# Attention tile 7: eight heads of all blocks first, transposes among the other exponentials, output projection over four banks

**Profiler page.** The page is one execution under the profiler, slowest core; times in us unless marked ns, Lnnn a source line. Parts: engine busy times, 40 slices in busy tenths (PEclk is TensorE's granted clock), DMA queues, the critical chain, the costliest instruction groups (busy, mean ns, idle before and its releaser), DMA issues.

```text
span 660.7 us, 11346 instructions
## 1 busy us (share of the span) xinstructions
PE 608.6 (92%) x3650; PEld 374.0 (57%) x3650; DVE 506.6 (77%) x1023; ACT 410.5 (62%) x1122; POOL 253.8 (38%) x296
## 2 busy tenths in 40 slices
PE   6796998999999989999996978999999999899996
PEld 4554777677677775767765654444444444344442
DVE  3856459679698696886956956899888996886986
ACT  2565278686796776967868545655645554499700
POOL 5762856867669577586635500000000000000110
PEclk9999899999999999999998899999999999999999
DMA  8702313333522533217236123110111023359657
GB/s 296 290 0 54 126 49 119 90 81 128 129 94 109 120 127 98 61 64 156 93 147 176 66 43 143 64 65 8 57 63 63 0 96 128 128 218 299 120 105 183
DMA packets 35681, 73.61 MB, mean 111 GB/s; under 512 B 20131, under 2 KB 21155, under 8 KB 30384
## 3 DMA queue, kind: packets, MB, share of 16 engines
q1 hardware_dynamic: 34448, 65.42, 30.2%
q0 software_dynamic: 1184, 7.61, 6.1%
HBM read 45.83 MB, written 22.55 MB: 103 GB/s over the span
## 4 chain that ended last, share of the span: by engine, by line
PE 46%; DVE 23%; ACT 16%; issue 7%; DMA 5%; POOL 1%; DVEq 0%; SPq 0%; ACTq 0%
PE ps L1566 17%; ACT pr L637 9%; PE ps L1291 7%; PE ps L1605 6%; PE ps L1404 3%; DVE nmx L909 3%; PE ps L1377 3%; DVE stats L868 2%; DMA out<-x1in 2%; PE ps L1348 2%; PE ps L1390 2%; DVE amax L972 2%; PE ps L1394 2%; DMA res<-WqT 2%; ACT dev L661 2%
## 5 line engine op out<-in xcount | busy, mean ns | idle before, releaser
L1566 PE MATMUL ps<-xqT,wguT 128*128 128x512 bf16 x704 | 154.9, 379 | 1.2 <-DVE xqT L1161 0.6
L637 ACT ACTIVATE pr<-ps,nmx 128x77 f32<-128x77 f32 x512 | 135.4, 364 | 32.6 <-DVE nmx L909 32.0
L1566 PEld LDWEIGHTS ps<-xqT,wguT 128*128 128x128 bf16 x704 | 67.4, 98 | 85.2 <-DVE hs L1187 4.0
L774 ACT ACTIVATE sg<-ps,sgu_x 128x512 f32<-128x512 f32 x88 | 60.5, 688 | 75.8 <-PE ps L1566 73.3
L1291 PE MATMUL ps<-xT,wq 128*128 128x512 f32 x384 | 98.5, 407 | 6.9 <-DVE xT L894 6.9
L1404 PE MATMUL ps<-wo,oT 128*128 128x512 f32 x384 | 99.8, 407 | 3.8 <-DVE oT L940 2.0
L578 POOL DMA_DIRECT2D out<-x1in x7 | 6.8, 975 | 242.7 <-DVE x1in L1233 242.7
L1291 PEld LDWEIGHTS ps<-xT,wq 128*128 128x128 f32 x384 | 71.3, 192 | 28.2 <-DVE xT L894 5.2
L1404 PEld LDWEIGHTS ps<-wo,oT 128*128 128x128 f32 x384 | 70.3, 191 | 22.0 <-DVE oT L940 3.1
L531 POOL TENSOR_TENSOR pr<-pr,inv 128x512 f32<-128x512 f32 x64 | 67.4, 1053 | 5.0
L1605 PE MATMUL ps<-wdT,wguT 128*128 128x512 bf16 x308 | 67.2, 379 | 1.9 <-DVE wguT L1226 1.9
(11 more groups left out here) (134 smaller groups left out, 912.6 us busy)
## 6 DMA issues: line engine op xcount, KB each, us to landing
res<-x SPq DMA_DIRECT2D x8, 1024.0 KB, 5.6
out<-res SPq DMA_DIRECT2D x8, 1024.0 KB, 4.4
x1in<-out SPq DMA_DIRECT2D x8, 1024.0 KB, 4.9
xin<-x SPq DMA_DIRECT2D x7, 1024.0 KB, 6.4
out<-x1in POOLq DMA_DIRECT2D x7, 1024.0 KB, 8.1
stage<-w_gu SPq DMA_DIRECT2D x11, 512.0 KB, 3.8
h_dram<-hst SPq DMA_DIRECT2D x22, 256.0 KB, 2.0
hs<-h_dram SPq DMA_DIRECT2D x2, 2816.0 KB, 11.5
```

The costliest lines, as they stand in the source:

```text
L637: m = act.activation(pr[:, k, h * KEYS:(h + 1) * KEYS], src, ACT.Exp, bias=nmx[:, k, at:at + 1], scale=-1.0, **sums)
L774: done(act.activation(sg[:, n % 2, :], ps[:, 2 * GU_BANK[n], :], ACT.Silu, scale=sgu_x[:, it:it + 1]), "silu")
L1566: m = pe.matmul(ps[:, 2 * GU_BANK[n] + part, :], wguT[:, k, part * I + it * P:part * I + (it + 1) * P], xqT[:, par, k, :], start=(k == 0), ...
```

**Timings so far.**

| | before |
|---|---|
| time, median of 3 | 662.27 us (661.22 to 662.75) |
| the profiled execution: time, span | 662.41 us, 660.7 us |
| busy over the span: PE, DVE, ACT, POOL | 92%, 77%, 62%, 38% |
| first scores of tile 7 | at 346.68 us |
| second attention product of tile 7 | at 385.43 us |
| first gate matmul | at 408.12 us |
| PE, DVE, ACT busy from 346 to 408 | 48.7, 45.6, 38.2 us of 62 |

**Reference program.**

```python
qh, kh, vh = heads(layernorm(x) @ Wq.T + bq), heads(ctx @ Wk.T + bk), heads(ctx @ Wv.T + bv)
attn = softmax(qh @ kh.T * 32 ** -0.5)
x = x + merge(attn @ vh) @ Wo.T + bo
def quant(v, clip):                       # one scale for the whole tensor
    scale = sigmoid(clip) * max(abs(v)) / 127
    return clip_(round(v / scale), -128, 127) * scale
y = quant(layernorm(x), clip_x)
h = quant(silu(y @ q8(w_gate).T) * (y @ q8(w_up).T), clip_down)
x = x + h @ q8(w_down).T                  # q8: one scale for each row of a weight
```

**Patch.** Only tile 7 is handled anew (`ends(t)`). Its scores come as the first octet of all four blocks and then the second, over three pairs of banks. The first octet's transposes stand among the second octet's exponentials, with banks of their own, and the attention products write banks 4 and 5. The first two groups of tile 7's output projection are done for blocks 0 to 2 around the second product, and its four blocks lie in four banks (0, 1, 6, 7), so none waits for another's `x1`. The projection of tile 6, done during tile 7, alternates between two banks. Tile 0's second norm (`norm2_first`) goes from DVE to POOL, ahead of the last `w_round`. The orders on ACT and DVE are written out. Tiles 0 to 5 stay as they are.

```diff
+LAST_PAIRS = (2, 4, 6, 2, 4, 6, 4, 6)
+LAST_T_BANKS = (2, 3, 2, 3, 2, 3, 6, 7, 2, 3)
+LAST_O_BANKS = (0, 1, 6, 7)
...
-        def o_bank(t, k):
-            return ps[:, k % 2 if isinstance(t, int) and t == TILES - 1 else 1, :]
+            if ends(t):
+                return ps[:, LAST_O_BANKS[k], :]
+            return ps[:, 1 - k % 2 if isinstance(t, int) and t == TILES - 2 else 1, :]
...
@@ POOL @@
+            def norm2_first():
+                landed(pool, "ld_y0", 1)
+                after(pool, "ln2_keep", 0)
+                after(pool, "rstd_keep", 0)
+                for k in range(SUBS):
+                    row = x1in[:, 0, k, :]
+                    done(pool.tensor_scalar(row, row, mv2[:, 0, k, 0:1], rstd2[:, 0, k:k + 1], ALU.subtract, ALU.mult),
+                         "norm2")
...
@@ POOL, after w_round(t, 0) @@
+                if ends(t):
+                    ln2_(t - 1)
+                    norm2_first()
+                    w_round(t, 1)
+                    return
...
@@ ACT @@
+            def last_tile(t):
+                for k, hf in halves(t)[:-1]:
+                    exps(t, k, hf)
+                pT_copy0(t, 0)
+                exps(t, SUBS - 1, 1)
+                pT_copy0(t, 2)
+                pT_copy0(t, 4)
+                o_lead(t, 0)
+                o_lead(t, 1)
+                pT_copy0(t, 5)
+                pT_copy0(t, 7)
+                abs_dev(t - 1, 0, 0)
+                abs_dev(t - 1, 0, 1)
+                pT_copy0(t, 8)
+                pT_copy0(t, 9)
+                abs_dev(t - 1, 0, 2)
+                abs_dev(t - 1, 0, 3)
+                w_whole(t, 0)
+                o_lead(t, 2)
+                o_lead(t, 3)
+                w_whole(t, 1)
...
@@ DVE @@
+            def last_tile(t):
+                neg_max(t, 0, 0)
+                neg_max(t, 1, 0)
+                x1(t - 1, 0, 0)
+                neg_max(t, 2, 0)
+                inv_sum(t, 0, 0)
+                neg_max(t, 3, 0)
+                ln2_stats(t - 1, 0, 0)
+                inv_sum(t, 1, 0)
+                x1(t - 1, 0, 1)
+                neg_max(t, 0, 1)
+                inv_sum(t, 2, 0)
+                neg_max(t, 1, 1)
+                ln2_stats(t - 1, 0, 1)
+                inv_sum(t, 3, 0)
+                x1(t - 1, 0, 2)
+                inv_sum(t, 0, 1)
+                neg_max(t, 2, 1)
+                pT_copy1(t, 1)
+                neg_max(t, 3, 1)
+                inv_sum(t, 1, 1)
+                inv_sum(t, 2, 1)
+                pT_copy1(t, 3)
+                inv_sum(t, 3, 1)
+                x1(t - 1, 0, 3)
+                ln2_stats(t - 1, 0, 2)
+                ln2_stats(t - 1, 0, 3)
+                ln2_mean(t - 1)
+                o_trail(t, 0)
+                o_trail(t, 1)
+                w_max(t, 0, [0, 1])
+                pT_copy1(t, 6)
+                w_inv(t, 0)
+                for k in range(SUBS):
+                    ln2_max(t - 1, k)
+                ln2_run(t - 1)
+                w_max(t, 1, [0, 1])
+                w_inv(t, 1)
+                o_trail(t, 2)
+                o_trail(t, 3)
...
-                    if last and s == ("T", 0):
-                        norm2(0, 0, 1)
...
@@ PE @@
+            def o_last(k, groups):
+                after(pe, "o_trail", TILES - 1, max(groups))
+                if 0 in groups:
+                    if k < 2:
+                        after(pe, "x1", TILES - 2)
+                    else:
+                        after(pe, "pT_copy1" if LAST_T_BANKS.index(LAST_O_BANKS[k]) in COPY1 else "pT_copy0", TILES - 1)
+                o_blocks(TILES - 1, k, groups)
+
+            def last_tile(t):
+                scores(t, 1, 0, 0)
+                scores(t, 1, 1, 0)
+                o_proj(t - 1, 0)
+                scores(t, 1, 2, 0)
+                scores(t, 1, 3, 0)
+                o_proj(t - 1, 1)
+                scores(t, 1, 0, 1)
+                scores(t, 1, 1, 1)
+                o_proj(t - 1, 2)
+                scores(t, 1, 2, 1)
+                p_T(t, 0)
+                p_T(t, 1)
+                scores(t, 1, 3, 1)
+                o_proj(t - 1, 3, range(BEGUN))
+                p_T(t, 2)
+                p_T(t, 3)
+                o_blocks(t - 1, 3, range(BEGUN, KT))
+                p_T(t, 4)
+                attn(t, 1, 0)
+                for n in range(CHUNKS, CHUNKS + 3):
+                    p_T(t, n)
+                o_last(0, range(BEGUN))
+                p_T(t, 8)
+                p_T(t, 9)
+                o_last(1, range(BEGUN))
+                attn(t, 1, 1)
+                o_last(2, range(BEGUN))
+                for k in range(SUBS - 1):
+                    o_last(k, range(BEGUN, KT))
+                o_last(SUBS - 1, range(KT))
...
-            o_part(2)
-            o_part(3)
-            for k in range(2, SUBS):
-                o_proj(TILES - 1, k)
```

More of the change, by code:

```diff
@@ L273, in begins, with ends, by_octets @@
             return isinstance(t, int) and t == 0
+        def ends(t):
+            return isinstance(t, int) and t == TILES - 1
+        def by_octets(t):
+            return begins(t) or ends(t)
         def nth_half(t, k, hf):
-            return SUBS * hf + k if begins(t) else 2 * k + hf
+            return SUBS * hf + k if by_octets(t) else 2 * k + hf
         def halves(t):
-            return [(k, hf) for hf in range(2) for k in range(SUBS)] if begins(t) else \
+            return [(k, hf) for hf in range(2) for k in range(SUBS)] if by_octets(t) else \
                 [(k, hf) for k in range(SUBS) for hf in range(2)]
@@ L289, in x_bank, with t_bank, a_bank @@
             return ps[:, 2 if k == KT - 1 else 0, :]
-        def t_bank(n):
-            return ps[:, 2 + n % 4, :]
+        def t_bank(t, n):
+            return ps[:, LAST_T_BANKS[n] if ends(t) else 2 + n % 4, :]
+        def a_bank(t, g):
+            return (4 if ends(t) else 6) + g % 2
         def copy_of(n):
@@ L300, in s_bank @@
         def s_bank(t, k, hf):
+            if ends(t):
+                return LAST_PAIRS[nth_half(t, k, hf)]
             if begins(t) and hf:
@@ L649, in pT_copy0 @@
                     landed(act, "v_moved", V_MOVES)
-                done(act.activation(pT[:, n % CHUNKS, :], t_bank(n), ACT.Copy), "pT_copy0")
+                done(act.activation(pT[:, n % CHUNKS, :], t_bank(t, n), ACT.Copy), "pT_copy0")
             def abs_dev(t, par, k):
@@ L667, in o_lead, with tile @@
                     after(act, "o_proj", t - 1)
-                done(act.activation(oT[:, 0, g, :], ps[:, 6 + g % 2, :], ACT.Copy), "o_lead")
-            def tile(t, par, first, last):
+                done(act.activation(oT[:, 0, g, :], ps[:, a_bank(t, g), :], ACT.Copy), "o_lead")
+            def tile(t, par, first):
                 for k in range(SUBS):
-                    if not last and k in (0, SUBS - 1) and not first:
+                    if k in (0, SUBS - 1) and not first:
                         x_lead(t + 1, k)
@@ L675, in tile @@
                         exps(t, k, 0)
-                    if not last and 0 < k < SUBS - 1 and not first:
+                    if 0 < k < SUBS - 1 and not first:
                         x_lead(t + 1, k)
@@ L683, in tile @@
                 for s in SECOND_HALF:
-                    if s[0] == "Q" and not last:
+                    if s[0] == "Q":
                         q_lead(t + 1, s[1])
@@ L694, in tile @@
                         o_lead(t, 2 * s[1] + 1)
-                    ln2_step = (LN2_AT_LAST if last else LN2_AT).get(s, "") if not first else ""
+                    ln2_step = LN2_AT.get(s, "") if not first else ""
                     for k in range(SUBS):
@@ L721, in body @@
             def body(i, first, last):
-                tile(i * 2, 0, first, False)
-                tile(i * 2 + 1, 1, False, last)
+                tile(i * 2, 0, first)
+                if last:
+                    last_tile(TILES - 1)
+                else:
+                    tile(i * 2 + 1, 1, False)
             pairs(act, body)
@@ L946, in x1, with ln2_stats, ln2_mean @@
                 done(dve.tensor_tensor(res[:, par, k, :], o_bank(t, k), res[:, par, k, :], ALU.add), "x1")
[L948 to L952, removed]
+            def ln2_stats(t, par, k):
+                after(dve, "x1", t, k)
+                done(dve.bn_stats(stats2[:, k, :], res[:, par, k, :]), "ln2_stats")
+            def ln2_mean(t):
                 after(dve, "ln2_var", t - 1)
@@ L988, in norm2, with tile @@
                                            ALU.subtract, ALU.mult), "norm2")
-            def tile(t, par, nth2, first, last):
+            def tile(t, par, nth2, first):
                 for k in range(SUBS):
@@ L1002, in tile @@
                         inv_sum(t, k - 1, 1)
-                    if not last and k == SUBS - 1:
+                    if k == SUBS - 1:
                         x_trail(t + 1, k)
-                    if not (last and k in LAST_FILL.values()):
-                        x1(t - 1, 1 - par, k)
```

(76 more changed lines are left out.)

6 lines of the change are left out of this document (2 added, 4 removed).

**Predicted.** No engine is full in tile 7; a relay of small waits sets the pace, and what the tile saves the kernel saves. 8.5 us gained less about 2.4 lost is net 6.1: 656.1 us, range 653.5 to 659.5.

**Outcome.** Faster: a run takes 0.78% less time than it did.

The changed kernel takes 657.62 us (median) where the kernel before takes 662.44 us in the same series; the ratio is 0.9922, with a 95% interval from 0.99 to 0.9943, so 5.2 us with some 1.4 us to either side. The ratio is taken over the fast executions alone, without one far slower one of each kernel (776.89 us before, 1218.95 us after); the two medians are 4.8 us apart. The prediction was 656.1 us, 653.5 to 659.5.

What follows compares the result with a forecast made beforehand.

Steps and rivals of the forecast that it cites:

- VectorE's norm: Tile 7: VectorE spends 4.32 us on tile 0's norm ahead of the copies the first product needs; the norm leaves VectorE.
- the give-back: End of tile 7: GpSimd's four norms delay ScalarE's last weight pass to near 390, deviations queue behind: about 2.4 us lost.
- The exponentials' end hardly moves: Tile 7: the exponentials stay, about 18 us in a row, so their end, near 367.5 before, hardly moves.
- The first product near 369, the second at 377.5: Tile 7's attention products: the first near 369 instead of 375.8, the second at 377.5, 8 us earlier.
- Behind it 30 projection matmuls at 0.24 us, ended at 389.6: After tile 7's second product: 30 projection matmuls, 7.2 us, ending at 389.6 instead of 398.1, 8.5 us gained.
- The strongest other way, the clock falling over the second product and the last matmuls: TensorE's granted clock falls there, 9.4 us come back, 665.5 us; slower given 0.07.
- Net 6.1 us: Whole kernel: 8.5 us gained at tile 7's end, about 2.4 us given back, net 6.1 us.

**Why the prediction was right.**

The direction, the size and the place of the gain came out. Most of the sum came out term by term; one cause in it (VectorE's norm) was given too much weight, one term (the give-back) was nearly twice too large, and one wait (ScalarE's first weight pass) was not seen.

**What makes the kernel faster: tile 7's second attention product starts 7.85 us earlier.** Counted from the tile's first scores it moves from 38.7 to 30.9 us between the two kernels, both run with plain weight transfers in place of the turning ones, and 1.4 us of that are lost again before the gate stage, which leaves the 6.5 us by which the largest value is known earlier. The product moves because a whole row of waits that ended close together in front of it is cleared at once. None that was taken by itself was worth more than 1.5 us. (In what follows the old order is that of the kernel before, where both octets of a block come together, and a weight pass is ScalarE's work on a weight slab that GpSimd has rounded.)

- With nothing but the norm of tile 0 moved from VectorE to GpSimd, the first product came 1.2 us and the second 1.5 us earlier; in time the gain was 0.14% and not certain.
- With TensorE's waits among the exponentials filled by matmuls, so that the granted clock held at 1.00 there, the second product came no earlier (38.8 us).
- With the norm moved and the projection of tile 6 put among the old scores, the first product stayed at 27.8 us, against 27.9 with the norm's move alone; with ScalarE's second weight pass moved and the clock held as well, at 27.7. The best of these old orders took 0.31% off the time (0.11 to 0.51%), where the change takes off 0.98% with plain transfers and 0.78% as it is.
- With the new order and the first octet's transposes put back behind the exponentials, the first product was at 24.2 us, and with them in their new place at 22.8.

So with the norm, the projection, the second weight pass and the clock taken care of, the old order still stays near 27.7 us, and the chain of waits of the kernel with the norm and the projection moved shows what holds it there: GpSimd divides the tile's last octet, ending 24.1 us after the first scores, then rounds a weight slab in 1.43 us; ScalarE passes over the slab in 1.47 us and only then copies the fifth transposed chunk that the first product needs. In the changed kernel the first octet of all blocks is divided by 14.8 us (21.5 in that kernel), ScalarE's list has the weight passes behind the copies of both octets, and the first product no longer waits for the last octet's division: it starts at 370.16, and that division ends at 371.42. Only the last exponentials still stand in front of it, since ScalarE copies the third and the fifth chunk behind them.

What the runs don't separate is how the step from 27.7 to 24.2 us splits between the octet order and the moved first weight pass. A kernel with the old octet order, that pass moved and the waits filled was not run. In the old-order kernel with the clock held the fifth chunk was transposed at 371.6 and its copy began only at 374.58, behind the pass; without the pass the product could have started near 372.5, 24.8 us after the scores (an estimate from that trace), if no further wait stood behind. By this estimate the pass would carry 2.9 of the 3.5 us, and the octet order would be worth little beyond making room for the 1.4 us of overlap; no run shows it. Nor was the rest taken by itself: of the 7.85 us, 6.3 are won up to the first product and 1.6 between the two products (9.6 us before, 8.05 after), where no old-order kernel came under 9.3.

Point by point:

- *The exponentials' end hardly moves*: right, 20.7 instead of 20.9 us after the first scores.
- *The first product near 369, the second at 377.5*: right. From the first scores that was 22.3 and 30.8 us; the changed kernel has 22.8 and 30.8. Neither time was added up from rows in the prediction, so that both came out says where the gain lies, and not that its reasons were the right ones.
- *Behind it 30 projection matmuls at 0.24 us, ended at 389.6*: right; they took 7.12 us where 7.2 were forecast and ended 43.2 us after the first scores, 0.3 us later than forecast.
- *VectorE first spends 4.32 us on the norm ahead of the copies*: this was named as what holds the first product, and it was given too much weight. Without it the product gained 1.2 us, since the fifth transpose came behind a projection block, and the weight pass in front of its copy had ended only 0.5 us before.
- *The last weight pass gives back about 2.4 us*: the mechanism was right, the pass ended at 390.4 where "near 390" was forecast, but the term was mis-sized: 1.4 us were lost between the second product and the largest value. With the rounding moved in front of the four norms the largest value was known only 1.2 us earlier, because VectorE has two maxima to take in front of the last block's residual anyway.
- *The strongest other way, the clock falling over the second product and the last matmuls*: did not happen; the granted clock was 1.00 from 346 to 398. TensorE was busy 3.77 and 3.67 of 4 us where it had waited before, and the new order has no wait over 1.6 us up to the end of the projection.
- *Net 6.1 us*: 6.6 us in tile 7 of the profiled pair (8.2 us gained at the projection's end and 1.6 given back, where 8.5 and 2.4 were forecast, so the two errors partly cancel), 6.5 in the pair with plain transfers, 5.2 us (3.8 to 6.6) in time. In the profiled execution 1.5 us went at the start of the gate stage, where the clock was 0.72.

In the old order with the norm and the projection moved, the clock fell to 0.50 behind a wait of 3.5 us, and in the kernel whose wait was filled with matmuls the same transposes took 1.97 instead of 3.14 us. The Trainium skill, "TensorE: Matmul & The Clock Gate", Part 1, says that half rate is the default state and that activity releases it. The two traces agree as far as they go. Holding the clock won nothing there, since ScalarE's pass ended last.

**What to carry to other kernels.**

When several engines relay a tile's end, look for the waits that end just behind the longest one before taking that one away: here four removals in the old order moved the product from 29.1 to 27.7 us and then stopped at a weight pass that had not been named as a cause. Work that nobody needs soon belongs behind what the next engine waits for in the list of each engine, and it also carries its own producer's lateness with it: a pass of 1.47 us held the copy by 2.9 us, because it waited for the end of GpSimd's work. Filling an idle engine to hold its clock paid nothing in two kernels here, because another engine ended last: see first which one does.

**What the runs showed of the hardware.**

VectorE's four norms of 128x512 took 4.32 us in the kernel before, from 369.92, beside GpSimd's two weight roundings:

```profile
370.29 3.23 POOL L487 TENSOR_SCALAR stage<-stage,winv 128x1408 f32<-128x1408 f32 x2
```

Read one by one, the norms took 0.67, 1.68, 1.68 and 0.53 us. The two long ones ran beside the roundings of 1.62 us each; the last began at 373.7, when the roundings had ended (373.52). In the changed kernel's gate stage, where GpSimd had nothing to do, two took 0.99 us together, as this row of VectorE's timeline shows:

```profile
407.17 0.99 DVE L1044 TENSOR_SCALAR x1in<-x1in,mv,rstd 128x512 f32<-128x512 f32 x2
```

So some 2 of the 4.32 us were the neighbour's (an estimate: four at 0.53 us would make 2.1). The Trainium skill, "SBUF — State Buffer", section "Who interferes with whom", says that VectorE in its two-port modes and GpSimd take turns at one pair of ports, one of them fully blocked. The two long norms agree with that: each lasted about as long as the rounding beside it. GpSimd's own norms (8.23 us for four) ran at the pace of its other normalizations, 2.08 us each on the page before, while VectorE was busy with reductions and copies out of PSUM.

The clock at the start of the gate stage falls in some traces and not in others, and the order of the work does not settle it: from the maximum (the two matmuls that spread the largest value of all tiles) to the first activation of that stage it took 8.14 us in four traces, all of the old order, and 9.5 to 9.7 us in seven, three of the old order and all four of the new one. The waits of ScalarE show it, before and after the change:

```profile
410.04 0.69 ACT L774 ACTIVATE sg<-ps,sgu_x 128x512 f32<-128x512 f32 x1 [2.33 <-PE ps L1566]
```

```profile
405.68 0.69 ACT L831 ACTIVATE sg<-ps,sgu_x 128x512 f32<-128x512 f32 x1 [3.85 <-PE ps L1708]
```

So 1.5 us of the difference between two single executions can come from there. Each kernel left one trace, so how often it happens to one and the same kernel is not shown. Whether the longer wait of TensorE in front of the maximum (2.37 us after the change, 0.76 before) makes it more likely was not tried; three of the seven had the short wait.
